# Bias rows carried inside the message weights, input 0 loaded in two halves, batch-norm constants computed on VectorE with a shared power, and new instruction orders

## The chip, the cores and the metric

The kernel runs on the 8 cores of one Trainium2 chip. Each core takes 4 of the 32 inputs and shares nothing with the others. The metric is the device time of the slowest core, in microseconds (us); lower is better.

## The reference

Two layers with residuals. x is 32 x 256 x 128 (inputs, nodes, features), adj is 32 x 256 x 256.

```python
h = relu(layernorm(x))
x = x + L0(h, adj)
h = relu(layernorm(x))
x = x + L1(h, adj)

def L0(x, mask):
    h = relu(bn1(conv1(x^T)))                       # kernel width 1
    x_conv = relu(bn2(conv2(h)) + x^T)^T            # kernel width 17
    s = x @ w_se^T + b_se                           # 3 columns
    A = exp(-|s_n - s_m|^2) * mask
    x_nmp = A @ relu(x @ w_msg^T + b_msg)
    r, z, n: GRU gates on [x_conv, x_nmp] and x
    return (1 - z) * n + z * x

def L1(x, adj):
    Xp = x @ W_a;  A = Xp @ Xp^T
    A = A / (mag_n * mag_m);  e = A if A >= 0 else -0.2 * A
    att = softmax(where(adj > 0, e, -9e15))
    return elu(att @ x + bias)
```

bn(h) is h * scale + (b - m * scale) with scale = g / sqrt(v + 1e-5).

## The kernel before

Every core holds everything in its on-chip memory. The four inputs b = 0..3 form two pairs k = 0, 1; conv2 and the distances work on a pair, the rest on one input. The five engines run program blocks whose order is written out by hand, one call per step; semaphores tie them together. Steps take the input or pair as argument, so `hT_(2)` is step hT of input 2.

The stages of one input:

- `moments1`, `rstd1_`, `xn1_`: statistics of the first layer norm on VectorE (lines 641, 645), variance plus epsilon and its power -0.5 on GpSimd, named POOL in the trace (lines 366, 369), normalized rows on VectorE (line 651).
- `hT_` transposes on TensorE (line 973), and `h_cols` takes the positive part into hT on ScalarE (line 211).
- `conv1` (line 979), then `c1_cols` (line 447) and the rounded even half `c1_hi` (line 454) on ScalarE, with the batch-norm scale and shift bn_s, bn_b.
- `messages` (lines 986, 989): first a product of bias_ones with bias_parts, which puts the bias on every row, then hT with the message and embedding weights (in `mids`). Line 986 needs bias_parts: the bias row and its rounding rest on partitions 0 and 32, made on VectorE by `split_bias` (lines 658, 661) from `bias_rows`, which a small DMA of ScalarE's queue loads (line 528, 2 rows of 132).
- conv2 (`terms`, line 1020) works with sums and differences of taps: `conv2_common`, `conv2_odd`, `conv2_even`. Each product is done in three terms of rounded numbers, HH, HL and LH: high parts, high weights with the rest of the data, and rest of the weights with high data. The high weights are rounded (`sums_rounded`, `odd_rounded`, `even_rounded`, line 208 on ScalarE or VectorE) and the rest subtracted (`sums_rest`, `odd_rest`, `even_rest`).
- distances (`embedding`, `lrT_`, `dist`, `exp_dist`), `nmp`, then the gates, each product in three terms (lines 962 to 964).
- second layer norm, `xp`, `scores`, `row_norms`, `leaky`, `scaled`, `masked`, `prob_`, `probT_`, `pv`, `u_exp_`, `u_neg_`, `elu_`, `result`, and a store of each input from SP's queue (line 342), in the order 0, 1, 2, 3, each when both halves of `result` of its input are there.

Batch-norm constants: `norm_consts` on POOL (lines 385 to 393), five small operations, one of them a power; it stands behind `rstd1_(1)`.

Loads: SP's queue has input 0, `mids` (line 345), four parts of the conv2 taps (line 347, tile `raw`), inputs 2 and 3, the transposed adjacency, gate weights and the rest. ScalarE's queue has input 1 (line 526), the small vectors with the conv1 weights, tile `smalls` (line 527), and the bias rows (line 528).

`warm(count, n)` issues that many products of the identity whose result nobody reads (line 968). A 32-bit product stands in the trace as two records of 128x128 each.

Of the kernel before, what the change touches and what calls it, by code (L numbers as in the profile page):

```python
# [11 lines left out]
T = G * NT  # L12
C = G * N
# [8 lines left out]
HH, HL, LH = range(3)  # L22
S = 3
# [6 lines left out]
SLOPE = -0.2  # L30
MASKED = 3.0e38
# [10 lines left out]
BANK_CONV1 = (0, 1, 5, 7)
BANK_MSG = (2, 3, 6, 4)
BANK_SIDES = (4, 7)
BANK_DIST = (4, 4, 7, 4)
BANK_NMP = (6, 3, 5, 0)
BANK_COMMON = (1, 2)
BANK_CONV2 = (0, 1)
BANK_R = (1, 3, 5, 0)
BANK_ZI = (7, 5, 3, 2)  # L50
BANK_GRU = (0, 5, 0, 5)
BANK_H2T = (5, 3, 1, 3)
BANK_XP = (5, 3, 1, 3)
BANK_SCORE = (5, 2, 3, 0, 1, 0, 3, 4)
BANK_IMAG = (5, 5, 1, 7)
BANK_PROB = (2, 5, 7, 4, 2, 7, 1, 3)
BANK_PV = (2, 5, 3, 4, 2, 7, 1, 3)

def build(nc, x, adj, adj_t, small, mid, bias_in, att_in, w_taps0, w_taps1, w_taps2, w_taps3, w_gates, out):
# [6 lines left out]
    with ctx:  # L66
# [21 lines left out]
        bias_rows = sb("bias_rows", [Q + 1, SE_EVEN])  # L88
# [4 lines left out]
        half, eps = sb("half", [P, NT]), sb("eps", [P, NT])  # L93
        bn_v, bn_r, bn_s, bn_m, bn_b = (sb(n, [P, 2]) for n in ("bn_v", "bn_r", "bn_s", "bn_m", "bn_b"))
# [14 lines left out]
        var1, rstd1 = each("var1", [P, NT]), each("rstd1", [P, NT])  # L109
# [16 lines left out]
        gw = r_t  # L126
        x1 = each("x1", [P, NT, D])
# [23 lines left out]
        def ps_rows(n):  # L151
# [4 lines left out]
        small_loaded, mid_loaded, bias_loaded, att_loaded, gate_loaded = (  # L156
            sem(n) for n in ("small_loaded", "mid_loaded", "bias_loaded", "att_loaded", "gate_loaded"))
# [34 lines left out]
        H2T_MM, H2T_DONE, XP_MM, XP_DONE = 1, 2, 3, 4  # L192
# [143 lines left out]
        def _(sp):  # L336
# [25 lines left out]
        def _(pool):  # L362
            def rstd1_(b):
                pool.wait_ge(mv1_done, b + 1)
                pool.wait_ge(eps_made, 1)
                pool.tensor_tensor(var1[b][:, :], mv1[b][:, :, 1], eps[:, :], ALU.add).then_inc(var1_done, 1)
                pool.wait_ge(var1_done, b + 1)
                pool.wait_ge(half_made, 1)
                pool.tensor_tensor(rstd1[b][:, :], var1[b][:, :], half[:, :], ALU.pow).then_inc(rstd1_done, 1)

            def rstd2_(b):
# [3 lines left out]
                pool.tensor_tensor(rstd2[b][:, :], var2[b][:, :], half[:, :], ALU.pow).then_inc(rstd2_done, 1)  # L375

            def imag_(b):
                pool.wait_ge(mag2_done, NT * (b + 1))
                pool.tensor_tensor(imag[b][:, :], mag2[b][:, :], half[:, :], ALU.pow).then_inc(imag_done, 1)

            def norm_consts():
                norm = {v: vecs[:, n:n + BN2_G + 1:BN2_G] for v, n in (("g", BN1_G), ("b", BN1_B), ("m", BN1_M), ("v", BN1_V))}
# [8 lines left out]
                pool.tensor_tensor(bn_m[:, :], bn_s[:, :], norm["m"], ALU.mult).then_inc(bn_step, 1)
                pool.wait_ge(bn_step, 4)
                pool.tensor_tensor(bn_b[:, :], norm["b"], bn_m[:, :], ALU.subtract).then_inc(norms_made, 1)

            def gate_consts():
# [7 lines left out]
                                   ALU.mult, ALU.add).then_inc(biases_made, 1)  # L403

# [37 lines left out]
        def _(act):  # L442
# [60 lines left out]

            def row_norms(b, t):
# [862 lines left out]
```

## Time and profile before

| | us |
|---|---|
| runs | 78.22, 78.83, 79.81 |
| median | 78.83 |
| profiled execution, its own time | 79.06 |
| span of its slowest core (core 1) | 77.2 |
| outside the span | 1.86 |
| spans of the other cores | 74.5 to 77.0 |

| engine, core 1 | busy us | share |
|---|---|---|
| TensorE (PE) | 67.7 | 88% |
| TensorE weight load (PEld) | 60.2 | 78% |
| VectorE (DVE) | 58.8 | 76% |
| ScalarE (ACT) | 45.2 | 59% |
| POOL | 15.1 | 20% |

A row of the timeline gives start, duration, engine, line, operation, tiles and shapes, and in brackets the idle time of its engine before it with the instruction that ended it. PEclk is TensorE's granted clock as a share of full speed, 1.00 for 2.4 GHz and 0.50 for 1.2 GHz. A DMA row ends with the time from issue to landing. Times are counted from the span's start.

### The profile page before, as it was taken

To read this page: it belongs to the slowest core of one execution; us is meant where nothing else is said; L and a number is where in the kernel's file an instruction comes from. 1 tells how busy PE (TensorE), PEld (TensorE's weight loads), DVE (VectorE), ACT (ScalarE), POOL (GpSimd) and SP (SyncE) were. 2 spreads that over 40 slices of the span, in tenths; PEclk is the share of its full clock that TensorE was granted. 3 is DMA by queue.
4 is the path that set the end of the run, shared out by engine and by line. 5 is a ranking of instruction groups with operands and counts; after the bars stand their busy time and mean duration, and the time that the engine had idled before them with its cause. 6 is when DMAs were issued, how large, how long until landed. Compare 5 with 4: busy or idle time off the path is not lost.

```text
span 77.2 us, 1598 instructions; the slowest of 8 cores (74.5 to 77.2 us)
## 1 busy us (share of the span) xinstructions
PE 67.7 (88%) x458; PEld 60.2 (78%) x458; DVE 58.8 (76%) x216; ACT 45.2 (59%) x129; POOL 15.1 (20%) x55
## 2 busy tenths in 40 slices
PE   2993499999999999999999999999999798879900
PEld 2992475999988789999998899999966378669700
DVE  3152980999999679945389299699899898999980
ACT  0600148990479951824388733056589799999810
POOL 5468500033500000000000006004007543210000
PEclk9999758999999999999999999999999999999999
DMA  0957999996000000000000000000000000000052
GB/s 1 257 82 222 329 332 306 314 298 239 19 0 0 0 0 0 4 8 0 0 0 0 0 0 8 0 0 0 0 0 4 0 0 0 0 0 8 30 173 69
DMA packets 2892, 5.22 MB, mean 68 GB/s; under 512 B 322, under 2 KB 1732, under 8 KB 2884
## 3 DMA queue, kind: packets, MB, share of 16 engines
q1 hardware_dynamic: 2592, 4.92, 21.8%
q10 hardware_dynamic: 292, 0.20, 0.9%
q14 instruction: 4, 0.03, 0.4%
q8 instruction: 4, 0.07, 0.4%
HBM read 4.60 MB, written 0.52 MB: 66 GB/s over the span
## 4 chain that ended last, share of the span: by engine, by line
PE 71%; ACT 11%; DMA 7%; DVE 4%; issue 2%; ACTq 1%; DVEq 0%
PE bank L1020 25%; DMA bias_rows<-bias_dram 7%; PE bank L964 6%; PE bank L963 6%; PE bank L962 5%; PE bank L1013 4%; ACT edge L517 3%; PE bank L989 3%; PE bank L1112 3%; PE bank L979 3%; PE bank L1116 3%; ACT xn L523 3%; PE bank L1005 2%; PE bank L973 2%; ACT adjT L507 2%
## 5 line engine op out<-in xcount | busy, mean ns | idle before, releaser
L373 POOL TENSOR_TENSOR var<-mv,eps 128x2 f32<-128x2 f32 x4 | 1.3, 328 | 35.7 <-DVE mv L757 35.7
L968 PE MATMUL bank<-ident 128*128 128x128 f32 x34 | 6.8, 368 | 1.5 <-POOL ident L407 1.5
L968 PEld LDWEIGHTS bank<-ident 128*128 128x128 f32 x34 | 6.3, 280 | 1.5 <-POOL ident L407 1.5
L211 ACT ACTIVATE hT<-bank 128x256 f32<-128x256 f32 x4 | 1.5, 382 | 9.2 <-PE bank L973 9.2
L1020 PE MATMUL bank<-cv_hi,c_wl 128*128 128x256 f32 x34 | 5.5, 295 | 0.0
L1020 PE MATMUL bank<-cv_hi,c_wh 128*128 128x256 f32 x34 | 5.4, 290 | 0.0
L1020 PE MATMUL bank<-cv_lo,c_wh 128*128 128x256 f32 x34 | 5.2, 290 | 0.0
L1137 PE MATMUL bank<-r_t,raw 128*128 128x128 f32 x32 | 4.9, 287 | 0.1
L1020 PEld LDWEIGHTS bank<-cv_hi,c_wl 128*128 128x128 f32 x34 | 4.6, 189 | 0.3
L1020 PEld LDWEIGHTS bank<-cv_hi,c_wh 128*128 128x128 f32 x34 | 4.6, 189 | 0.1
L1137 PEld LDWEIGHTS bank<-r_t,raw 128*128 128x128 f32 x32 | 4.3, 190 | 0.5 <-ACT raw L208 0.3
L1116 PE MATMUL bank<-z_t 128*128 128x256 f32 x16 | 4.2, 386 | 0.5 <-ACT z_t L208 0.5
L1020 PEld LDWEIGHTS bank<-cv_lo,c_wh 128*128 128x128 f32 x34 | 4.4, 189 | 0.1
L473 ACT ACTIVATE n_hi<-bank 128x256 fp32r<-128x256 f32 x4 | 1.5, 385 | 4.8 <-PE bank L1013 4.8
L517 ACT ACTIVATE edge<-edge,rmin 128x256 f32<-128x256 f32 x8 | 4.1, 521 | 0.0
L1013 PE MATMUL bank<-edge,msg 128*128 128x256 f32 x16 | 4.1, 379 | 0.0
L973 PE MATMUL bank<-ident,xn 128*128 128x128 f32 x8 | 2.1, 353 | 2.3 <-DVE xn L651 2.3
L777 DVE SCALAR_TENSOR_TENSOR edge<-bank,imag,edge 128x256 f32<-128x256 f32 x8 | 3.7, 480 | 0.4 <-PE bank L1122 0.4
L1020 PE MATMUL bank<-cv_hi,c_sh 128*128 128x256 f32 x18 | 3.9, 309 | 0.0
L962 PE MATMUL bank<-h_hi,g_wh 128*128 128x256 f32 x12 | 3.8, 318 | 0.0
L258 DVE TENSOR_TENSOR edge<-edge,adjT 128x512 f32<-128x512 f32 x4 | 2.7, 681 | 1.4 <-ACT edge L469 1.4
L1116 PEld LDWEIGHTS bank<-z_t 128*128 128x128 f32 x16 | 2.7, 190 | 1.2 <-ACT z_t L208 0.9
(153 smaller groups left out, 224.9 us busy)
## 6 DMA issues: line engine op xcount, KB each, us to landing
adjT<-adj_t_dram SPq DMA_DIRECT2D x2, 512.0 KB, 9.9
adj_in<-adj_dram SPq DMA_DIRECT2D x2, 512.0 KB, 12.2
raw<-w_taps_dram SPq DMA_DIRECT2D x3, 256.0 KB, 6.7
g_w<-w_gates_dram SPq DMA_DIRECT2D x1, 576.0 KB, 10.2
out_dram<-msg SPq DMA_DIRECT2D x4, 128.0 KB, 1.7
x_in<-x_dram SPq DMA_DIRECT2D x3, 128.0 KB, 7.1
raw<-w_taps_dram SPq DMA_DIRECT2D x1, 320.0 KB, 6.4
mids<-mid_dram SPq DMA_DIRECT2D x1, 130.0 KB, 3.0
```

Source lines behind the costliest of these rows:

```text
L258: eng.tensor_tensor(edge[b][:, :, :], edge[b][:, :, :], adjT[k][:, g * NT:(g + 1) * NT, :], ALU.mult).then_inc(edge_done[b], 1)
L517: act.activation(att[b][:, t, :], att[b][:, t, :], ACT.Exp, scale=-1.0, bias=rmin[b][:, t:t + 1], accum_out=rsum[b][:, t:t + 1]).then_inc( ...
L777: dve.scalar_tensor_tensor(att[b][:, t, :], ps_cols(BANK_IMAG[b]), imag[b][:, t:t + 1], att[b][:, t, :], ALU.mult, ALU.mult).then_inc(an_d ...
L962: pe.matmul(out, w_hi, v_hi, start=start, stop=False, skip_group_check=shared)
L963: pe.matmul(out, w_hi, v_lo, start=False, stop=False, skip_group_check=shared)
L964: return pe.matmul(out, w_lo, v_hi, start=False, stop=stop, skip_group_check=shared)
L968: pe.matmul(bank[:, n, 0:P], ident[:, :], ident[:, :], start=True, stop=True)
L973: last = pe.transpose(bank[:, BANK_HT[b], t * P:(t + 1) * P], xn1[b][:, t, :], ident[:, :])
L1013: last = pe.matmul(ps_cols(BANK_NMP[b]), msg[b][:, m, :], edge[b][:, m, :], start=(m == 0), stop=(m == NT - 1))
L1020: last = pe.matmul(out, (w_lo if term == LH else w_hi)[:, m, :], (v_lo if term == HL else v_hi)[:, :, of], start=(start and n == 0), stop= ...
L1116: pe.matmul(ps_cols(BANK_SCORE[NT * b + t]), xpT[b][:, t * P:(t + 1) * P], xpT[b][:, :], start=True, stop=True).then_inc(score_mm, 1)
L1137: last = pe.matmul(bank[:, BANK_PV[NT * b + t], 0:D], probT[b][:, m, t * P:(t + 1) * P], h2b[b][:, m, :], start=(m == 0), stop=(m == NT - 1))
```

## The change

- The bias rows come as 132 more columns of `mids`, in rows 0 and 32; their own DMA and tile are gone. `split_bias` rounds all 33 rows in one operation and waits for `mids`.
- Input 0 is loaded in halves of 64 partitions, the first by SP's queue and the second by ScalarE's, ahead of input 1. The small vectors are issued third there, where the bias rows were.
- `norm_consts` moves from POOL to VectorE. bn's variance plus epsilon (`norm_vars`, VectorE) goes into two further columns of var1 of input 1, and POOL's power of that input has four columns. POOL loses the five operations of the constants; VectorE gains four, `norm_vars` and the three of `norm_consts`.
- bank numbers, and the orders of all engines' calls, are new. Eleven warm products start the kernel, not thirteen, none stands between hT(0) and hT(1), and four single ones stand elsewhere.
- Code for inputs in `LATE` and `JOINT` is added and not used, as both are empty.

```diff
-BANK_HT = (0, 1, 4, 7)
+BANK_HT = (0, 0, 4, 1)
...
-        bias_rows = sb("bias_rows", [Q + 1, SE_EVEN])
+        bias_rows = mids[0:Q + 1, W_BIAS:W_BIAS + SE_EVEN]
...
-            load_x(0)
+            sp.dma_start(x_in[0][0:64, :, :], x[0][0:64]).then_inc(x_loaded[0], 16)
             sp.dma_start(mids[:, :], mid).then_inc(mid_loaded, 16)
...
+                if b == NORMS_WITH:
+                    pool.wait_ge(bn_step, 1)
+                width = NT + 2 if b == NORMS_WITH else NT
+                pool.tensor_tensor(rstd1[b][:, 0:width], var1[b][:, 0:width], half[:, 0:width],
+                                   ALU.pow).then_inc(rstd1_done, 1)
...
             rstd1_(0)
             rstd1_(1)
-            norm_consts()
+            rstd1_(2)
             gate_consts()
-            rstd1_(2)
...
+            act.dma_start(x_in[0][64:128, :, :], x[0][64:128]).then_inc(x_loaded[0], 16)
             act.dma_start(x_in[1][:, :, :], x[1]).then_inc(x_loaded[1], 16)
             act.dma_start(smalls[:, :], small).then_inc(small_loaded, 16)
-            act.dma_start(bias_rows[0:Q + 1:Q, :], bias_in.broadcast_to([2, SE_EVEN])).then_inc(bias_loaded, 16)
...
-                dve.wait_ge(x_loaded[b], 16)
+                dve.wait_ge(x_loaded[b], X_PARTS[b] * 16)
...
+            def norm_vars():
+                dve.wait_ge(small_loaded, 16)
+                dve.tensor_scalar(var1[NORMS_WITH][:, NT:NT + 2], norm["v"], 1.0, BN_EPS,
+                                  ALU.mult, ALU.add).then_inc(bn_step, 1)
+
+            def norm_consts():
+                dve.wait_ge(rstd1_done, NORMS_WITH + 1)
+                dve.tensor_tensor(bn_s[:, :], rstd1[NORMS_WITH][:, NT:NT + 2], norm["g"], ALU.mult).then_inc(bn_step, 1)
+                dve.wait_ge(bn_step, 2)
+                dve.tensor_tensor(bn_m[:, :], bn_s[:, :], norm["m"], ALU.mult).then_inc(bn_step, 1)
+                dve.wait_ge(bn_step, 3)
+                dve.tensor_tensor(bn_b[:, :], norm["b"], bn_m[:, :], ALU.subtract).then_inc(norms_made, 1)
...
             def split_bias():
-                dve.wait_ge(bias_loaded, 16)
-                for row in (0, Q):
-                    last = dve.tensor_copy(bias_parts[row:row + 1, :], bias_rows[row:row + 1, :])
-                last.then_inc(bias_split, 1)
+                dve.wait_ge(mid_loaded, 16)
+                dve.tensor_copy(bias_parts[:, :], bias_rows).then_inc(bias_split, 1)
...
             moments1(0)
             moments1(1)
-            split_bias()
+            norm_vars()
             xn1_(0)
             xn1_(1)
+            norm_consts()
+            h_rounded(dve, 0)
+            split_bias()
             tap_sums(0)
...
-            warm(13, 0)
+            warm(11, 0)
             hT_(0)
-            warm(2, 1)
+            pe.wait_ge(hT_done[0], 1)
             hT_(1)
```

VectorE at the start, before: the end of the statistics of input 1 (mv11), the bias, and the normalized rows of input 0 (xn10).

```order
L645 BN_AGGR mv11<-stat11 128x2 [waits stat1_done]
L645 BN_AGGR mv11<-stat11 128x2
L658 CAST bias_parts<-bias_rows 1x132 [waits bias_loaded]
L658 CAST bias_parts<-bias_rows 1x132
L661 TENSOR_TENSOR bias_parts<-bias_rows,bias_parts 1x132 [waits bias_split]
L651 TENSOR_SCALAR xn10<-x_in0,mv10,rstd10 128x128 [waits rstd1_done]
```

The same place now, where the last name counts the input (xn10 and xn11 are xn1 of inputs 0 and 1, var11 is var1 of input 1).

```order
L663 BN_AGGR mv11<-stat11 128x2 [waits stat1_done]
L663 BN_AGGR mv11<-stat11 128x2
L677 TENSOR_SCALAR var11<-smalls 128x2 [waits small_loaded]
L669 TENSOR_SCALAR xn10<-x_in0,mv10,rstd10 128x128 [waits rstd1_done]
L669 TENSOR_SCALAR xn10<-x_in0,mv10,rstd10 128x128
L669 TENSOR_SCALAR xn11<-x_in1,mv11,rstd11 128x128 [waits rstd1_done]
```

The wait ahead of xn10 is for the small vectors and no longer for the bias rows, and one operation stands there where three stood.

ScalarE from the first eviction to the weights' rounding, before (c10 and cv_hi0 belong to pair 0, c2_wh and c2_sh are the rounded taps and sums).

```order
L211 ACTIVATE hT1<-bank 128x256
L208 ACTIVATE h_hi0<-hT0 128x256
L447 ACTIVATE c10<-bank,bn_b,bn_s 128x256 x2
L454 ACTIVATE cv_hi0<-bank,bn_b,bn_s 128x128 x2
L208 ACTIVATE c2_wh<-raw 128x4x128
L208 ACTIVATE cv_hi0<-c1_d0 128x4x129
L208 ACTIVATE c2_wh<-raw 128x5x128
```

And now.

```order
L221 ACTIVATE hT1<-bank 128x256
L457 ACTIVATE c10<-bank,bn_b,bn_s 128x256
L464 ACTIVATE cv_hi0<-bank,bn_b,bn_s 128x128
L457 ACTIVATE c10<-bank,bn_b,bn_s 128x256
L464 ACTIVATE cv_hi0<-bank,bn_b,bn_s 128x128
L218 ACTIVATE c2_sh<-c2_s 128x384
L218 ACTIVATE c2_sh<-c2_s 128x256
L218 ACTIVATE c2_wh<-raw 128x4x128
L218 ACTIVATE c2_wh<-raw 128x5x128
```

The rounding of h of input 0 and of the differences (cv_hi0 from c1_d0) moves to VectorE, and the rounding of the first two parts of the sums (c2_sh) comes from there.

VectorE at the end, before (msg is the output of an input, xn its last operand; x2 counts equal rows).

```order
L293 TENSOR_TENSOR msg0<-xn10,x10 128x128
L790 RECIPROCAL rinv3<-rsum3 128x1
L798 SCALAR_TENSOR_TENSOR xn12<-bank,rinv2,xn12 128x128
L794 TENSOR_SCALAR xn12<-xn12 128x128
L790 RECIPROCAL rinv3<-rsum3 128x1
L293 TENSOR_TENSOR msg1<-xn11,x11 128x128
L798 SCALAR_TENSOR_TENSOR xn12<-bank,rinv2,xn12 128x128
L794 TENSOR_SCALAR xn13<-xn13 128x128
L293 TENSOR_TENSOR msg2<-xn12,x12 128x128 x2
L794 TENSOR_SCALAR xn13<-xn13 128x128
L798 SCALAR_TENSOR_TENSOR xn13<-bank,rinv3,xn13 128x128 x2
L293 TENSOR_TENSOR msg3<-xn13,x13 128x128 x2
```

And now.

```order
L853 TENSOR_SCALAR xn13<-xn13 128x128
L303 TENSOR_TENSOR msg0<-xn10,x10 128x128
L857 SCALAR_TENSOR_TENSOR xn13<-bank,rinv3,xn13 128x128
L853 TENSOR_SCALAR xn13<-xn13 128x128
L303 TENSOR_TENSOR msg2<-xn12,x12 128x128
L857 SCALAR_TENSOR_TENSOR xn13<-bank,rinv3,xn13 128x128
L303 TENSOR_TENSOR msg3<-xn13,x13 128x128 x2
```

The second half of the output of input 0 (the first row of the piece before, the second of the piece now) stood fourteen operations ahead of the end and stands six ahead of it.

## Rows read from the trace of the kernel before

**Rows 1.** Cores: span and mean granted TensorE clock.

```profile
core 0: 77.0 us, clock 0.977
core 1: 77.2 us, clock 0.976
...
core 3: 74.7 us, clock 1.000
core 4: 75.9 us, clock 0.996
...
core 6: 77.0 us, clock 0.978
```

**Rows 2.** Timeline of core 3, from the first transpose to conv2.

```profile
7.42 0.44 PE L973 MATMUL bank<-ident,xn 128*128 128x128 f32 x2
...
7.89 0.38 ACT L211 ACTIVATE hT<-bank 128x256 f32<-128x256 f32 x1 [4.00 <-PE bank L973]
...
11.43 0.61 PE L1020 MATMUL bank<-cv_hi,c_sh 128*128 128x256 f32 x3
```

**Rows 3.** Timeline, the first transpose of core 4 and of core 6.

```profile
8.74 0.44 PE L973 MATMUL bank<-ident,xn 128*128 128x128 f32 x2 [1.48 <-DVE xn L651]
...
8.64 0.44 PE L973 MATMUL bank<-ident,xn 128*128 128x128 f32 x2 [1.94 <-DVE xn L651]
```

**Rows 4.** Timeline of core 1, from the inputs' statistics to conv2.

```profile
4.65 0.71 POOL L369 TENSOR_TENSOR rstd<-var,half 128x2 f32<-128x2 f32 x1
4.70 0.25 DVE L645 BATCH_NORM_AGGREGATE mv<-stat 128x2 f32<-128x6 f32 x2
...
7.21 0.48 DVE L658 CAST bias_parts<-bias_rows 1x132 fp32r<-1x132 f32 x2 [2.27 <-DMA bias_rows<-bias_dram]
...
8.06 1.12 DVE L651 TENSOR_SCALAR xn<-x_in,mv,rstd 128x128 f32<-128x128 f32 x4
...
8.72 0.69 PE L973 MATMUL bank<-ident,xn 128*128 128x128 f32 x2 [2.28 <-DVE xn L651]
...
13.99 0.62 PE L1020 MATMUL bank<-cv_hi,c_sh 128*128 128x256 f32 x3
```

**Rows 5.** Windows of core 1: PE, PEld, DVE, ACT, POOL busy, PEclk, DMA, GB/s.

```profile
10.00:12.00 2.00, 2.00 (x8) 1.32 (x6) 1.23 (x4) 1.11 (x3) 0.00 (x0) 0.50 1.01 334
...
14.24:56.14 41.90, 41.90 (x318) 39.54 (x318) 34.16 (x110) 23.84 (x57) 4.48 (x8) 1.00 0.11 35
56.14:72.00 15.86, 14.09 (x86) 10.71 (x84) 14.91 (x65) 15.28 (x60) 4.69 (x8) 1.00 0.01 2
```

**Rows 6.** Waits of core 1, and the first DMA of its chain.

```profile
DVE bias_parts L658 <- DMA bias_rows<-bias_dram: 2.3, 1, 2.3
...
1.65 5.54 DMA bias_rows<-bias_dram
```

**Rows 7.** DMA issues with us to landing: two of core 1, one of core 7.

```profile
raw<-w_taps_dram SPq DMA_DIRECT2D x1, 320.0 KB, 6.4
...
smalls<-small_dram ACTq DMA_DIRECT2D x1, 71.0 KB, 3.2
...
smalls<-small_dram ACTq DMA_DIRECT2D x1, 71.0 KB, 5.1
```

**Rows 8.** Groups by form, core 1, ScalarE and POOL: count, busy us, mean ns.

```profile
L447 ACT ACTIVATE c<-bank,bn_b,bn_s 128x256 f32<-128x256 f32 x4 | 2.3, 568 | 0.4 <-PE bank L979 0.4
...
L208 ACT ACTIVATE c_wh<-raw 128x512 fp32r<-128x512 f32 x3 | 1.9, 622 | 0.0
...
L454 ACT ACTIVATE cv_hi<-bank,bn_b,bn_s 128x128 fp32r<-128x128 f32 x4 | 1.7, 454 | 0.0
...
L208 ACT ACTIVATE c_wh<-raw 128x640 fp32r<-128x640 f32 x1 | 0.7, 720 | 0.0
...
L389 POOL TENSOR_TENSOR bn_s<-bn_r,smalls 128x2 f32<-128x2 f32 x1 | 0.2, 196 | 0.1
```

**Rows 9.** Line 342 of core 1, the stores: ns min/median/max, first and last start us.

```profile
L342 SPq DMA_DIRECT2D out_dram<-msg x4: 332/338/347, 72.3 to 75.0; - x4
```

More of the change, by code:

```diff
@@ L12 @@
 T = G * NT
+LATE = ()
+JOINT = ()
 C = G * N
@@ L30 @@
 SLOPE = -0.2
+NORMS_WITH = 1
 MASKED = 3.0e38
@@ L37, with build @@
 NSMALL = NVEC + D
-W_MSG, W_A, NMID = 0, SE_EVEN, SE_EVEN + D
-BANK_HT = (0, 1, 4, 7)
[L42 to L59, printed above, removed]
+W_MSG, W_A, W_BIAS, NMID = 0, SE_EVEN, SE_EVEN + D, 2 * SE_EVEN + D
+BANK_HT = (0, 0, 4, 1)
+BANK_CONV1 = (1, 0, 5, 6)
+BANK_MSG = (2, 1, 4, 2)
+BANK_SIDES = (1, 6)
+BANK_DIST = (6, 1, 0, 3)
+BANK_NMP = (5, 0, 1, 1)
+BANK_COMMON = (0, 4)
+BANK_CONV2 = (3, 0)
+BANK_R = (1, 5, 2, 1)
+BANK_ZI = (7, 2, 3, 4)
+BANK_GRU = (1, 4, 1, 0)
+BANK_H2T = (2, 2, 3, 2)
+BANK_XP = (3, 2, 3, 2)
+BANK_SCORE = (3, 4, 2, 1, 3, 7, 2, 7)
+BANK_IMAG = (7, 4, 4, 1)
+BANK_RROW = (0, 0, 0, 0)
+BANK_PROB = (1, 3, 3, 0, 2, 7, 5, 0)
+BANK_PV = (1, 5, 3, 0, 2, 7, 5, 0)
+def build(nc, x, adj, adj_t, small, mid, att_in, w_taps0, w_taps1, w_taps2, w_taps3, w_gates, out):
     fp32 = mybir.dt.float32
@@ L1169, in _ @@
-            lrT_(0)
-            conv2_common(0, 2, LH)
-            conv1(2)
-            conv2_common(0, 2, HH)
-            messages(2)
-            hT_(3)
-            conv2_common(0, 1, LH)
-            dist(0)
+            conv2_odd(0, 1, HL)
+            conv2_even(0, 0, HL)
+            pe.wait_ge(msg_done[1], 1)
+            lrT_(0)
+            conv2_common(0, 3, HH)
+            hT_(2)
+            conv2_common(0, 3, HL)
+            conv2_odd(0, 0, HL)
+            messages(2)
+            conv1(2)
@@ new lines, in _ @@
+            conv2_odd(0, 0, LH)
+            conv2_common(0, 2, HL)
+            pe.wait_ge(lrT_done, 1)
+            hT_(3)
+            conv2_even(0, 1, HH)
+            dist(0)
+            conv2_common(0, 2, HH)
+            pe.wait_ge(msg_done[0], 1)
+            messages(3)
+            dist(1)
+            pe.wait_ge(ed_done, 1)
+            conv1(3)
+            conv2_common(0, 2, LH)
+            conv2_common(0, 1, HL)
+            pe.wait_ge(ed_done, 2)
+            gate_r_h(0)
+            gate_hn(0)
@@ new lines, in _ @@
+            conv2_common(0, 1, LH)
+            pe.wait_ge(c1_done, 3)
+            nmp(0)
+            conv2_even(0, 0, LH)
+            pe.wait_ge(msg_done[2], 1)
+            conv2_common(1, 0, HH)
+            pe.wait_ge(msg_done[3], 1)
+            gate_hn(1)
+            conv2_common(0, 0, LH)
+            conv2_common(0, 3, LH)
+            conv2_common(1, 2, LH)
+            gate_z_h(0)
+            pe.wait_ge(c1_done, 4)
+            lrT_(1)
+            gate_z_h(1)
+            conv2_common(1, 2, HH)
@@ L1236, in _ @@
-            gate_hn(3)
+            conv2_common(1, 2, HL)
+            pe.wait_ge(n_lo_done, 2)
+            dist(2)
+            conv2_common(1, 1, HL)
+            gate_z_n(1)
+            gate_in_n(1)
+            conv2_common(1, 1, HH)
+            pe.wait_ge(ed_done, 3)
+            conv2_odd(1, 0, HH)
+            conv2_common(1, 0, LH)
+            pe.wait_ge(c2_done, 2)
+            dist(3)
+            gate_r_c(0)
+            gate_z_n(0)
+            gate_r_n(1)
+            gate_in_c(0)
```

556 lines of the change are left out of this document (298 added, 258 removed).

## The prediction

> **What bounds the kernel now.** I read the cores first, since the slowest sets the time. Spans go from 74.7 us (core 3) to 77.2 (core 1) for the same program, and cores 1 and 6 of [rows 1] have a mean clock of 0.976 and 0.978 (core 0 with 77.0 us has 0.977) where cores 4 and 3 have 0.996 and 1.000. The trace of several cores then says what the difference is. The first transpose (TensorE, line 973) starts at 7.42 us on core 3 [rows 2], at 8.74 on core 4, 8.64 on core 6 [rows 3] and 8.72 on core 1 [rows 4]. Span less that start is 67.3 on core 3, 67.2 on core 4, and 68.4 and 68.5 on cores 6 and 1. So everything behind the first transpose is rigid: 67.2 us, plus 1.2 to 1.3 where the clock fell. The fall can be told by the idle time ahead of the transpose: core 4 idled 1.48 us and kept its clock, core 6 idled 1.94 [rows 3] and core 1 idled 2.28 [rows 4], and core 1's granted clock is 0.50, the lower of the two levels (1.2 GHz), from 10 to 12 us [rows 5].
>
> The waits and the chain of core 1 name what holds the transpose back: VectorE stands 2.3 us at the bias rows (line 658), whose DMA is 5.54 us of the chain [rows 6]. The timeline agrees: rstd of input 0 is ready at 4.65 + 0.71 = 5.36, VectorE is free at 4.95, but the bias copy stands ahead of xn(0) in its queue and starts at 7.21 [rows 4]. From 14.24 to 56.14 TensorE is busy for all 41.90 us; from 56.14 to 72.00 ScalarE is, for 15.28 of 15.86 [rows 5].
>
> **The start, part by part.** The bias DMA and the copy of its two rows leave the way of xn(0). In their place stands `norm_vars`, one 128x2 operation that waits for the small vectors. Their DMA landed 3.2 us after its issue on core 1 and 5.1 us after on core 7 [rows 7]; the issue moves from 1.17 to 1.65, behind half of input 0, so by the same latencies it lands between 4.9 and 6.8. A bound from the other side is the bias transfer itself, issued at 1.65 and landed at 7.19 [rows 6]. I take 6.2 for the core that comes last: nearer to core 7's latency, since the slowest of eight counts. Nothing in between pulls below 5.36, where rstd(0) is ready. From there to the transpose: `norm_vars` about 0.2 (POOL's 128x2 operations take 0.20 [rows 8]), then 0.66 from the start of xn to the transpose (8.06 to 8.72 [rows 4]). That gives a transpose at 7.05 against 8.72: **-1.7 us**, with -0.9 for a landing at 7.0 and -2.7 for one at 5.36.
>
> What is queued behind `norm_vars` is xn(0), xn(1) and the constants; POOL's power of input 1, widened from two columns to four, waits for it too (another 0.7 us, then xn(1) at 7.15). xn(0) is 0.56 of the 1.12 us for both [rows 4], so xn(1) is late by some 0.2 and its transpose could start at 7.8; the new wait for hT(0) lets it go at 7.9 anyway (0.47 from the transpose to the eviction and 0.38 for that, 7.42 to 7.89 and 8.27 in [rows 2]).
>
> Clock: 11 warm products in place of 13 remove four of the 26 records. Core 1's end at 8.72 - 2.28 = 6.44 [rows 4] becomes 6.0, so the idle time is about 1.05 us where 1.48 kept the clock. No fall: from transpose to the first conv2 product takes 11.43 - 7.42 = 4.01 us as on core 3 [rows 2], not 13.99 - 8.72 = 5.27 as on core 1 [rows 4]: **-1.26**. Cost if the cover is gone: the same 1.26 back.
>
> Splitting input 0 over both queues I cost at zero. VectorE is past the statistics of both inputs at 4.95 [rows 4], before the small vectors. Bounds: input 0 earlier has no use here; input 1 and the small vectors 0.48 later, which is in the sum above. The Trainium skill, "DMA: Bandwidth & Descriptors", Rules for kernel authors, speaks against this edit: two transfers to disjoint partition halves are not worth making, since both halves are spread over the same 16 engines. By that rule input 0 lands no sooner and the sum stays. The same page says there that a copy whose outermost dimension is under 16 keeps to at most that many engines; by it the two bias rows rode on two engines, while the small vectors, with 128 rows, ride on all, and need not be as late.
>
> The weights grow by 132 columns, 128 x 132 x 4 = 66 KB, at the 334 GB/s of [rows 5] 0.2 us more for each load behind them. Taps 0 landed 6.4 us after their issue [rows 7], at 8.0. Conv2 starts at about 11.4 in the new kernel, on core 3 at 11.43 now [rows 2] without a stall. Zero, at most 0.2.
>
> The power shared by the constants: three operations go off POOL, three small ones onto VectorE (0.2 each), ready about 1.1 us behind the transpose; conv1(0) is through at 1.7. Zero.
>
> **The chain to conv2.** Row by row with core 3's times, counted from the first transpose: hT(0) evicted at 0.85, hT(1) transposed from 0.87, conv1(0) at 1.1, conv1(1) at 1.7, messages(0) from 2.15 to 3.1, messages(1) to 4.05, a warm product, conv2 at 4.3. ScalarE beside it: c1 and its rounded half for both inputs (pace 0.46 and 0.34; busy 0.57 and 0.45 [rows 8]) from 1.8 to 3.4, and now the sums' rounding (384 columns, between 0.38 for 256 [rows 2] and 0.62 for 512 [rows 8]), done at 3.9. So 4.3 for 4.01: **+0.3**. Then ScalarE has the rounding of sums 1, odd 0, even 0, odd 1, even 1 in a row, 0.62 to 0.72 each [rows 8]; TensorE needs them at 4.6, 5.2, 5.7, 6.3 and 6.8, and they are ready at 4.4, 5.0, 5.7, 6.3, 6.8. That fits with nothing to spare: **+0.1**, between 0 and 1.0 if each comes 0.2 late.
>
> **Middle and tail.** The number of products between conv2's start and the last gate is the same, and TensorE has no gap there: 41.9 us before and after, lower bound. In the tail the same instructions are reordered. ScalarE is idle for 0.58 of 15.86 us, VectorE for 0.95 [rows 5], so a better order can give at most about 0.6, a worse one can cost as much; I take zero. Stores: the store of input 0 now waits for `result(0,1)`, six VectorE operations ahead of the end. The four stores are issued at 72.3 to 75.0, 0.34 each [rows 9]; with the first at about 73.6 of core 1's time instead, three issues of 0.34 are through before the last is due at 75.0. Zero, up to 0.3 if they pile up.
>
> **Sum.** -1.7 - 1.26 + 0.3 + 0.1 = -2.5 us on the profiled execution's 79.06, so 76.5. The median of the runs, 78.83, lies 0.2 below that execution: **76.3 us**, ratio 0.968.
>
> **Rivals.**
> 1. *The small vectors take the place of the bias rows, and the kernel is slower.* The bias rows were issued at 1.65 and came at 7.19 among the taps' packets; the small vectors now have that slot. Place: VectorE at `norm_vars`. If they land at 8.0, with taps 0, the transpose is at 8.85, the idle time is 2.8, the clock falls, and conv2 starts at 8.85 + 4.3 + 1.3 = 14.45 + 0.2 for a slow hT(1): 0.7 later than 13.99. Time 79.5. It decides from a landing at 7.4. For it: 7.19 on core 1 [rows 6] and 5.1 us of latency on core 7 [rows 7]. Against: 71 KB in 128 rows landed 3.2 us after issue on core 1 [rows 7].
> 2. *The clock falls all the same* on one core, through a landing near 7.0 or the new stop between hT(0) and hT(1). Place: 9 to 12 us. 76.3 + 1.3 = 77.6. For it: cores 0, 1 and 6 have the lower mean clock now [rows 1]. Against: 1.48 us was harmless [rows 3].
> 3. *The new orders of ScalarE and VectorE starve conv2*: each rounding 0.2 late, and once more in the second half. 76.3 + 1.0 = 77.3. For it: the fit above has no slack. Against: with the orders of before, TensorE had no gap in 42 us [rows 5].
> 4. *The tail's order also pays*: the 0.6 of ScalarE's idle time, and the small vectors at 5.7. 75.2.
> 5. *The bias wait was not the last to end*: mids or inputs hold the transpose anyway. Then nothing comes of the start and the chain's 0.4 is added: 79.2. Against: VectorE's queue is empty from 4.95 [rows 4].
>
> **How the numbers follow.** Forecast 0.47; rival 4 0.14, rival 2 0.17, rival 3 0.12, rival 1 0.07, rival 5 0.03. 2% is 1.6 us, about what a measurement of this kernel can tell from no change, so faster ends at 77.25: it takes 0.44 of the forecast, 0.14 of rival 4, 0.04 each of rivals 2 and 3, so 0.66. Slower begins at 80.4: the far part of rival 1 (landing after 8.5, or joined with 3), 0.04. Same: 0.30. Range: 75.0 (rival 4 with 0.2 to spare) to 78.0 (rival 2 with 0.4 on top) leaves out rival 1, rival 5 and a little of the rest.
>
> **What would show it.** In the new profile: VectorE waits for the small vectors' DMA, or for nothing, ahead of xn, and no longer for bias rows; first transpose between 6.0 and 7.6 on all cores; granted clock 1.00 on each core from 8 to 14 us; conv2 4.3 us behind the first transpose; TensorE busy for 41.9 us from there but for some tenths; 21 us from the last gate to the end. Wrong if a core's clock is 0.50 there, if the small vectors land past 7.4, or if TensorE shows gaps on rounded taps that sum to over 1 us.

## The result, and the profile after

The changed kernel takes 84.04 us in the median (83.50 to 84.42, 4 runs), the kernel before 79.32 beside it (78.22 to 80.26). Ratio 1.071 [1.060, 1.081]: 7.1% slower. Ratios leave out slow runs, in which the cores of one die were over 1% longer at a lower clock or the time was over 1.5% above the fastest of the same kernel, among them the profiled one of 83.50 us shown below, so the ratio isn't that of the two medians. On another chip, with six runs, it was 1.0775 [1.0744, 1.0806].

The cores after:

```profile
core 0: 81.0 us, clock 0.945
core 1: 80.8 us, clock 0.945
core 2: 80.9 us, clock 0.934
core 3: 81.1 us, clock 0.934
core 4: 79.5 us, clock 0.999
core 5: 80.3 us, clock 0.948
core 6: 81.6 us, clock 0.936
core 7: 79.3 us, clock 0.957
```

Before, cores 2, 3 and 4 kept 0.996 or more; now six of eight are under 0.95. The length of conv1's four products tells more than the mean: before, it was 1.33 or 1.34 us on five cores and 1.84 to 1.97 on cores 0, 1 and 6, and now it is 1.96 or 1.97 on all eight. The slowest core's timeline, to lay beside [rows 4]:

```profile
0.73 0.57 ACTq L546 DMA_DIRECT2D x_in<-x_dram  x1
...
1.34 0.83 ACTq L547 DMA_DIRECT2D x_in<-x_dram  x1
...
2.20 0.45 ACTq L548 DMA_DIRECT2D smalls<-small_dram  x1
...
3.29 0.49 DVE L659 BATCH_NORM_STATS2 stat<-x_in 128x6 f32<-128x128 f32 x2 [1.84 <-DMA x_in<-x_dram]
...
6.64 0.49 DVE L659 BATCH_NORM_STATS2 stat<-x_in 128x6 f32<-128x128 f32 x2 [2.58 <-DMA x_in<-x_dram]
...
8.52 0.17 DVE L677 TENSOR_SCALAR var<-smalls 128x2 f32<-128x2 f32 x1 [1.11 <-DMA smalls<-small_dram]
...
8.60 0.60 DVE L669 TENSOR_SCALAR xn<-x_in,mv,rstd 128x128 f32<-128x128 f32 x2
8.86 1.01 POOL L384 TENSOR_TENSOR rstd<-var,half 128x4 f32<-128x4 f32 x1 [1.18 <-DVE var L677]
9.25 0.44 PE L1045 MATMUL bank<-ident,xn 128*128 128x128 f32 x2 [2.74 <-DVE xn L669]
...
9.91 0.60 DVE L669 TENSOR_SCALAR xn<-x_in,mv,rstd 128x128 f32<-128x128 f32 x2 [0.71 <-POOL rstd L384]
...
10.65 0.66 PE L1045 MATMUL bank<-ident,xn 128*128 128x128 f32 x2 [0.97 <-DVE xn L669]
11.11 1.96 PE L1051 MATMUL bank<-hT,smalls 128*128 128x256 f32 x4
...
16.52 1.41 PE L1092 MATMUL bank<-cv_hi,c_sh 128*128 128x256 f32 x5
```

The bias wait is gone, as the change says. But the small vectors are issued at 2.20 and used at 8.52, and VectorE's queue stands behind them. POOL's four-column power waits for the same operation and takes 1.01 us (0.71 for two columns in [rows 4]), so the second transpose is 1.40 behind the first. TensorE idles 2.74 and then 0.97, with one transpose of 0.44 between.

Its DMA issues, with us to landing (compare [rows 7], where the small vectors took 3.2 and 5.1):

```profile
mids<-mid_dram SPq DMA_DIRECT2D x1, 196.0 KB, 3.0
x_in<-x_dram ACTq DMA_DIRECT2D x1, 128.0 KB, 5.3
...
smalls<-small_dram ACTq DMA_DIRECT2D x1, 71.0 KB, 6.3
x_in<-x_dram SPq DMA_DIRECT2D x1, 64.0 KB, 2.2
x_in<-x_dram ACTq DMA_DIRECT2D x1, 64.0 KB, 2.5
```

On all eight cores the small vectors take 5.6 to 6.6 us and input 1 4.9 to 6.2. Before, input 1 took 2.6 to 3.5. The windows of the same core (columns as [rows 5]):

```profile
8.00:12.00 4.00, 1.78 (x7) 1.17 (x7) 2.63 (x13) 0.77 (x2) 1.01 (x1) 0.72 0.97 296
12.00:16.00 4.00, 4.00 (x12) 2.66 (x12) 2.39 (x8) 3.79 (x9) 0.00 (x0) 0.50 0.98 327
16.00:17.50 1.50, 1.50 (x9) 1.50 (x8) 1.02 (x4) 1.50 (x5) 0.00 (x0) 0.50 1.00 317
17.50:60.00 42.50, 42.50 (x313) 40.30 (x312) 33.01 (x107) 20.18 (x50) 4.90 (x12) 0.97 0.05 12
```

After the idle time TensorE runs at the lower level, 1.2 GHz, through conv1, the messages and into conv2. Behind that it is busy for all 42.5 us. The chain, as [rows 6]:

```profile
2.20 6.30 DMA smalls<-small_dram
8.87 1.01 POOL rstd L384
9.91 0.61 DVE xn L669 x2
```

The slowest cores (1 before, 6 after) differ by 4.4 us of span. The first transpose is at 9.25 for 8.72 (+0.5), from there to conv2 it is 7.27 for 5.27 (+2.0), and from conv2 to the end 65.1 for 63.2 (+1.9).

### The profile page after: what moved, and what is told of

It reads as the page before. It is cut to its first block, busy times and chain, and to the rows that moved or that the text cites. A ratio compares the mean times of both kernels' runs of the same rounds, so it can differ in the third digit from the quotient of the medians.

```text
span 81.6 us, 1593 instructions; the slowest of 8 cores (79.3 to 81.6 us)
## 1 busy us (share of the span) xinstructions
PE 71.0 (87%) x454; PEld 63.0 (77%) x454; DVE 59.3 (73%) x220; ACT 44.2 (54%) x127; POOL 14.3 (18%) x50
## 4 chain that ended last, share of the span: by engine, by line
PE 70%; ACT 12%; DMA 8%; DVE 2%; issue 2%; ACTq 2%; POOL 1%; DVEq 0%; POOLq 0%
PE bank L1092 25%; DMA smalls<-small_dram 8%; PE bank L1034 6%; PE bank L1035 5%; PE bank L1036 5%; PE bank L1061 4%; PE bank L1085 4%; ACT edge L531 4%; PE bank L1051 3%; PE bank L1232 3%; PE bank L1228 2%; ACT xn L537 2%; PE bank L1077 2%; PE bank L1058 2%; ACT adjT L521 2%
## 5 line engine op out<-in xcount | busy, mean ns | idle before, releaser
L1253 PE MATMUL bank<-r_t,raw 128*128 128x128 f32 x32 | 5.4, 290 | 0.8 <-ACT raw L218 0.7
L1092 PEld LDWEIGHTS bank<-cv_hi,c_wh 128*128 128x128 f32 x34 | 5.3, 224 | 0.0
L659 DVE BATCH_NORM_STATS2 stat<-x_in 128x6 f32<-128x128 f32 x8 | 1.9, 284 | 4.4 <-DMA x_in<-x_dram 4.4
L479 ACT ACTIVATE edge<-bank 128x512 f32<-128x512 f32 x4 | 2.4, 596 | 3.7 <-PE bank L1077 3.7
L1045 PEld LDWEIGHTS bank<-ident,xn 128*128 128x128 f32 x8 | 1.0, 157 | 4.2 <-DVE xn L669 3.0
L1092 PE MATMUL bank<-cv_lo,c_sh 128*128 128x256 f32 x18 | 4.0, 316 | 0.0
```

The lines of the kernel that those rows point to most:

```text
L1045: last = pe.transpose(bank[:, BANK_HT[b], t * P:(t + 1) * P], xn1[b][:, t, :], ident[:, :])
L1092: last = pe.matmul(out, (w_lo if term == LH else w_hi)[:, m, :], (v_lo if term == HL else v_hi)[:, :, of], start=(start and n == 0), stop= ...
L1253: last = pe.matmul(bank[:, BANK_PV[NT * b + t], 0:D], probT[b][:, m, t * P:(t + 1) * P], h2b[b][:, m, :], start=(m == 0), stop=(m == NT - 1))
```

## The experiments

Three theories stood at first. **L:** loads land late because of the extra copy at the start, and the clock falls after the wait. **N:** the wait for the small vectors ahead of the normalized rows costs it, wherever the loads stand. **O:** the new orders cost it. The pieces of edits below leave out what follows from them, such as the counts of waits. Every ratio is to the kernel before on the same chip.

**1. Input 0 whole again in the changed kernel.**

```diff
-            sp.dma_start(x_in[0][0:64, :, :], x[0][0:64]).then_inc(x_loaded[0], 16)
+            load_x(0)
...
-            act.dma_start(x_in[0][64:128, :, :], x[0][64:128]).then_inc(x_loaded[0], 16)
```

> The changed kernel with input 0 whole on SP's queue again; ScalarE's queue has input 1 and the small vectors, as before, and nothing third. Theory L (the extra piece on ScalarE's queue pushes input 1 and the small vectors back): both land at 3.5 to 4.5 us as in the kernel before, the first transpose starts near 6.2, the clock holds on most cores, and 84.0 falls to 76 to 78. Theory N (the wait for the small vectors ahead of the normalized rows is at fault, wherever the loads stand): they still come at 6 or later, 80 to 82. Theory O (the new orders cost the time): 82 to 84 with an early transpose.

The four runs were 76.92, 80.02, 80.33 and 81.62 us against 77.19. One of them lies in the range of theory L; in each of the other three one or two cores had a clock of 0.935 to 0.953, and theory L hadn't foreseen that. In the execution of 80.02 us seven cores had spans of 74.0 to 75.2, core 6 had 78.1. The small vectors landed after 3.3 to 4.9 us, the first transpose was at 5.67 to 6.78 and conv2 at 10.56 to 11.52, except on core 6:

```profile
6.78 0.44 PE L1044 MATMUL bank<-ident,xn 128*128 128x128 f32 x2 [0.58 <-DVE xn L668]
8.18 0.41 PE L1044 MATMUL bank<-ident,xn 128*128 128x128 f32 x2 [0.97 <-DVE xn L668]
8.43 1.92 PE L1050 MATMUL bank<-hT,smalls 128*128 128x256 f32 x4
```

There idle times of 0.58 and 0.97 were enough for the lower level (conv1 1.92 us; 1.40 on core 4, which idled 0.46 and 0.97 and kept its clock). With a whole input 0 the fastest run is back at the kernel before, so the halves carry most of the loss; what is left in the other runs is the clock of one or two cores.

**2. The constants on POOL again, halves kept.** `norm_vars` no longer stands ahead of xn(0).

```diff
-            norm_vars()
             xn1_(0)
             xn1_(1)
-            norm_consts()
...
+            pool_norm_consts()
```

> The changed kernel with the constants back on POOL with a power of their own, so nothing on VectorE waits for the small vectors ahead of the normalized rows; the loads stay as changed. Theory N: the transpose of input 0 no longer waits for 8.5 and starts at 7.8 or earlier (VectorE still stops at the statistics of input 1, which lands at 6.6 to 7.5); 82 to 83. Theory L: little is won, since input 1 and the small vectors, which conv1 also needs, are still late; 82.5 to 84. Theory O: 84.

81.98 us, ratio 1.058 [1.050, 1.066]. The first transposes came back to 6.66 to 7.75, but input 1 still took 4.0 to 5.1 us and the small vectors 5.6 to 6.5. The wait moved to the second transpose (7.96 to 9.05) and to conv1, which needs the small vectors too; conv2 began at 12.66 to 14.92, and core 0's clock was 0.50 from 8 to 16 us. The time is just under the ranges of theories L and N: taking the constants out of VectorE's way gave one to two per cent, and the late loads cost the rest all the same.

**3. The kernel before, with the halves alone.**

```diff
-            load_x(0)
+            sp.dma_start(x_in[0][0:64, :, :], x[0][0:64]).then_inc(x_loaded[0], 16)
...
+            act.dma_start(x_in[0][64:128, :, :], x[0][64:128]).then_inc(x_loaded[0], 16)
             act.dma_start(x_in[1][:, :, :], x[1]).then_inc(x_loaded[1], 16)
```

> The kernel before with one edit: input 0 in halves over both queues, input 1 second, small vectors third, bias rows fourth on ScalarE's queue. Theory L: input 1 lands at 6.6 or later and the bias rows at 8 or later, the first transpose moves from 8.7 to 9.5 or later, the clock falls on nearly all cores; 81 to 83. Theory O: no change, 79.

82.71 us, ratio 1.072 [1.064, 1.080]: this one edit, on the old kernel, costs what the whole change costs. The transposes stand behind input 1 and then the bias rows, now fourth on ScalarE's queue: 8.90 to 9.98, after up to 3.65 us of idle time. The length of that time doesn't settle the clock by itself. Core 5 idled 1.73 us and conv1 took 1.86, but core 6 kept its clock:

```profile
9.61 0.44 PE L974 MATMUL bank<-ident,xn 128*128 128x128 f32 x2 [3.48 <-DVE xn L652]
...
10.61 1.33 PE L980 MATMUL bank<-hT,smalls 128*128 128x256 f32 x4
```

**4. The kernel before, with only the bias rows among the message weights**, and their rounding behind the normalized rows.

```diff
-            act.dma_start(bias_rows[0:Q + 1:Q, :], bias_in.broadcast_to([2, SE_EVEN])).then_inc(bias_loaded, 16)
...
-            split_bias()
             xn1_(0)
             xn1_(1)
+            split_bias()
```

> The kernel before with the bias rows among the message weights and their rounding behind the normalized rows of inputs 0 and 1; loads otherwise, constants and orders as before. If the start is what the recorded prediction took it for, the first transpose moves from 8.7 to about 6.1, the clock holds, and the time is 75.5 to 77. If the clock or a later load takes the gain back: 78 to 79.

76.43 us, ratio 0.989 [0.980, 0.998]. First transposes at 6.01 to 7.22, conv2 at 10.35 to 11.40, clocks 0.986 to 1.000. The bias wait was worth taking away, by about 1%. How much of that the new place of the rounding would give with the bias rows' own copy kept was not tried.

**5 and 6. The change with a whole input 0 and the clock held** (13 warm products at the start, two calls more between the transposes), **and the same with the constants on POOL**, which leaves the bias rows, the new orders and the bank numbers.

```diff
-            warm(11, 0)
+            warm(13, 0)
             hT_(0)
+            warm(2, 1)
```

> Input 0 whole as in the run of that name, and TensorE's warm products as before: thirteen at the start and two between the transposes of inputs 0 and 1 (the wait for the eviction stays behind them). Theory W (what was left of the loss in some runs of whole input 0 is a clock that falls for want of work around the two transposes): the clock of all cores stays near 1.00, no run over 78, 76 to 77. Theory G (the 0.7 to 1.0 us gap between the transposes is too long all the same): some cores still fall, median 78 to 80.

> The same with the constants back on POOL: what is left of the change is the bias rows among the message weights, the bank numbers and the new orders. Beside the bias-in-mids edit of the kernel before (76.4 on this scale, 0.990 of before) it gives the price of the orders alone. Theory L (loads are everything): 76 to 76.8, ratio 0.98 to 1.00. Theory O: the orders cost 1 us or more, 77.5 or over.

77.55 us, ratio 1.004 [1.002, 1.006], and 77.26, 0.999 [0.996, 1.003]. The fifth is over its forecast of 76 to 77, and the sixth lies between its two. In nine of the fifth's ten runs, and in all twelve of experiment 14, no core's clock was under 0.983, so the warm products cure what the first experiment showed. The tenth run took 84.02 us, with 0.82 on cores 4 and 5. All of the change but the halves loses what the bias rows gained: 1.0% with the orders, 0.5% more with the shared power. In the traces the orders show in two places. From the first transpose to conv2 the sixth takes 4.42 to 4.67 us where the fourth takes 3.95 to 4.34, and from there to the end 63.3 to 63.7 where most cores of the fourth take 63.1 to 63.3.

**7 and 8. The fourth kernel with halves of 64 partitions, and with halves of 128 partitions x 512 bytes.**

```diff
+            sp.dma_start(x_in[0][:, 0, :], x[0][:, 0, :]).then_inc(x_loaded[0], 16)
...
+            act.dma_start(x_in[0][:, 1, :], x[0][:, 1, :]).then_inc(x_loaded[0], 16)
```

> The kernel before with the bias rows in the message weights (rounded behind the normalized rows) and input 0 in halves of 64 partitions over both queues, the small vectors third; no bias transfer is left. Theory L in the form that one more copy ahead of input 1 delays everything behind it: input 1 lands at 6 or later, VectorE stops at its statistics in front of the normalized rows of input 0, transpose at 7.5 or later, 79 to 82. If the delay in the halves run before came from the bias rows behind it alone: 76 to 77.

> The same, but input 0 is cut along its rows of nodes, so that each half has all 128 partitions with 512 bytes each, over the same two queues. If the number of copies ahead of input 1 is what delays it: as the run with 64-partition halves, within 0.5 us. If it is the 64 partitions: input 1 lands by 4.5 and the time is 76 to 77.

Ratios 1.012 [1.008, 1.016] and 1.014 [1.004, 1.023]. In both the small vectors took 5.8 to 6.7 us and input 1 4.0 to 5.6. So it isn't the 64 partitions. The seventh kernel was forecast at 79 to 82 us and took 78.8 in the median, a little less. The same halves cost 2.3% here and 7.2% in the third experiment, where xn(0) also waits for the last copy of the queue.

**9. The changed kernel, its clock held by 23 warm products and four more between the transposes.**

```diff
-            warm(11, 0)
+            warm(23, 0)
             hT_(0)
+            warm(4, 1)
```

> The changed kernel with its halves and its constants as they are, 23 in place of 11 warm products ahead of the first transposes and 4 more between the first and the second pair, so that TensorE doesn't stand idle while it waits. Loads, roundings and waits stay, so the small vectors still land 5.6 to 6.6 us after their issue and the first transpose is still at 8.6 to 9.6. If the lost time is the late start and the slower clock together, the clock's share comes back: most cores show 0.98 or more, the chain from the first transpose to conv2 takes 5 to 6 us and not 6.2 to 7.3, and the time is 79.5 to 81.5 against 84.0 of the changed kernel (ratio to the kernel before 1.02 to 1.05). If the late loads alone make it (the clock is incidental), it stays at 83 or more. If the clock alone makes it, it comes to 77.5 or less.

80.04 us, ratio 1.037 [1.034, 1.041]. Core 6, timeline and windows:

```profile
8.65 0.17 DVE L677 TENSOR_SCALAR var<-smalls 128x2 f32<-128x2 f32 x1 [1.97 <-DMA smalls<-small_dram]
9.38 0.44 PE L1045 MATMUL bank<-ident,xn 128*128 128x128 f32 x2 [0.86 <-DVE xn L669]
...
10.79 0.41 PE L1045 MATMUL bank<-ident,xn 128*128 128x128 f32 x2
...
14.33 0.85 PE L1092 MATMUL bank<-cv_hi,c_sh 128*128 128x256 f32 x5
```

```profile
8.00:12.00 4.00, 2.93 (x20) 2.21 (x19) 2.50 (x13) 1.10 (x3) 1.01 (x1) 1.00 0.98 300
12.00:16.00 4.00, 4.00 (x28) 3.28 (x28) 3.60 (x13) 4.00 (x10) 0.00 (x0) 1.00 1.00 313
```

The wait is as long as before (transpose at 9.38), but the chain to conv2 takes 4.95 us and not 7.27 (4.6 to 5.0 over the cores, a little under the expected 5 to 6), and the rest 63.8, not 65.1. Against the fifth kernel, the clock is about half of the loss and the late loads the other half.

**10. The fourth kernel with one 8 KB copy, used by nothing, first on ScalarE's queue.**

```diff
+            act.dma_start(extra[:, :], small[:, 0:16]).then_inc(extra_loaded, 16)
             act.dma_start(x_in[1][:, :, :], x[1]).then_inc(x_loaded[1], 16)
```

> The kernel before with the bias rows among the message weights (76.43 when it was run), and one more copy of 8 KB (128 rows of 64 bytes, used by nothing) ahead of input 1 on ScalarE's queue. Input 0 stays whole on SyncE's queue. If the number of copies ahead on this queue is what made input 1 and the small vectors late, and not the bytes of the halves, it repeats the two kernels with halves: input 1 lands 4 to 5.5 us after its issue and the small vectors 5.5 to 6.7 after theirs, conv2 begins about 1 us later than without the copy, ratio 1.00 to 1.02. If it is the halves' bytes or the split itself, input 1 lands 2.6 to 3.2 after its issue, the small vectors 3.3 to 4.9, and the ratio stays at 0.98 to 0.995.

Ratio 1.008 [1.004, 1.012]. The DMA issues of core 0:

```profile
mids<-mid_dram SPq DMA_DIRECT2D x1, 196.0 KB, 4.6
x_in<-x_dram ACTq DMA_DIRECT2D x1, 128.0 KB, 4.7
smalls<-small_dram ACTq DMA_DIRECT2D x1, 71.0 KB, 6.1
extra<-small_dram ACTq DMA_DIRECT2D x1, 8.0 KB, 3.1
```

Over the cores input 1 takes 3.8 to 5.0 and the small vectors 6.1 to 6.9. Eight kilobytes did what 64 did. A copy ahead counts, and its bytes do not. It also puts off the issue of those behind it, input 1 from 0.72 to 1.15 us and the small vectors from 1.15 to 1.64. Whether the place or the later moment makes them slow isn't separated, as no run issued a copy later in the same place.

**11. The fourth kernel with both halves on SyncE's queue.**

```diff
-            load_x(0)
+            sp.dma_start(x_in[0][0:64, :, :], x[0][0:64]).then_inc(x_loaded[0], 16)
+            sp.dma_start(x_in[0][64:128, :, :], x[0][64:128]).then_inc(x_loaded[0], 16)
             sp.dma_start(mids[:, :], mid).then_inc(mid_loaded, 16)
```

> The same kernel (bias rows among the message weights, everything else as before) with input 0 in two halves of 64 partitions, both on SyncE's queue, ahead of the message weights. The number of copies at the start is that of the kernels with halves, but ScalarE's queue holds only input 1 and the small vectors. If a copy more on the same queue is what counts, input 1 and the small vectors land as with the whole input (2.6 to 3.2 and 3.3 to 4.9 us after their issue), the message weights somewhat later, and the ratio is 0.985 to 1.00. If the count over both queues is what counts, the small vectors land 5.5 us or more after their issue and the ratio is 1.01 or more.

Ratio 1.004 [1.001, 1.008], a touch above the first theory's range. Input 1 takes 2.1 to 2.5 us and the small vectors 2.1 to 3.3, the fastest of any run. So one more copy on SyncE's queue does ScalarE's no harm. The message weights are also issued later here, at 1.95, which may be why these two copies are faster still. What I had not reckoned with is that input 0 itself pays: its second half, second on the queue, was issued at 1.33 and its statistics began only at 5.40 on core 0, and the transposes were at 7.36 to 8.39.

**12. The fourth kernel again.**

> The kernel of the fourth experiment again, in more rounds and on the chip of the three kernels beside it: the bias rows' columns among the message weights, nothing else changed. Expected at 0.98 to 0.998 of the kernel before, so that the other parts of the change have all to be left out for a gain. If its first result was chance, the ratio is 1.00 or above.

76.23 us, ratio 0.990 [0.985, 0.994], as expected. Core 0's DMA issues, to lay beside experiment 10:

```profile
mids<-mid_dram SPq DMA_DIRECT2D x1, 196.0 KB, 4.1
x_in<-x_dram ACTq DMA_DIRECT2D x1, 128.0 KB, 3.0
smalls<-small_dram ACTq DMA_DIRECT2D x1, 71.0 KB, 4.4
```

**13, 14 and 15. The price of the orders, and the change on one chip with its parts.** The fifth kernel with the output that the first store waits for moved forward; the fifth kernel as it was; the changed kernel again.

```diff
             elu_(1, 1)
+            result(dve, 0, 1)
             result(dve, 1, 0)
...
             u_neg_(3, 0)
-            result(dve, 0, 1)
```

> The fifth experiment's kernel (the change with a whole input 0 and more warm products) with one VectorE operation moved: the second half of the output of input 0, for which the first store waits, stands before the first half of input 1's output again and not behind the third input's. If the price of the new orders is the four stores leaving in one heap (issued within 1.8 us, 348 to 452 ns each, landing after 2.3 in the median, where the old order spreads them over 3.0 us, 338 ns each, landing after 1.8), the first store starts about 1.5 us earlier, the last is issued no later than before, and the span falls by 0.5 to 1.0 us against the fifth kernel's beside it: ratio to the kernel before 0.990 to 0.997. If the heap costs nothing and the orders lose elsewhere, the ratio is that of the kernel beside it, 1.00 to 1.006.

> The fifth experiment's kernel again, unchanged, to stand beside the one with the early result on the same chip. Expected at 1.002 to 1.006 of the kernel before, with the stores issued within 1.8 us, and 0.5 to 1.0 us above the kernel with the early result if the heap of stores is the price.

> The changed kernel again, on the chip of the kernels beside it. Against the fifth kernel it has the halves of input 0 and the fewer warm products; if these two are worth 3.3 per cent (late small vectors) and 3.3 per cent (clock), it stands at 1.06 to 1.08 of the kernel before, with most cores' clock at 0.93 to 0.96. A ratio of 1.04 or less would say that the first result held something of its chip.

Ratios 0.999 [0.996, 1.002], 1.002 [1.000, 1.004] and 1.078 [1.074, 1.081]. The stores of core 6 in the first, and in the second:

```profile
L352 SPq DMA_DIRECT2D out_dram<-msg x4: 332/338/348, 69.8 to 73.1; - x4
```

```profile
L352 SPq DMA_DIRECT2D out_dram<-msg x4: 348/437/447, 72.4 to 73.8; - x4
```

These rows give the time to issue a store (ns, min/median/max) and the first and last start. The heap is gone, but the time moved by only 0.2%, with intervals that overlap, where I had expected 0.5 to 1.0 us. From conv2's start to the end each core takes 63.2 to 63.3 us and not 63.4 to 63.9. The changed kernel's 1.078 is inside its forecast.

## Why the prediction was wrong

**The failed step** is "splitting input 0 over both queues I cost at zero", with input 1 and the small vectors "0.48 later". I moved the issue by one place and kept its latency. But the latency grows with the copy ahead: the small vectors went from second to third on ScalarE's queue, and their time to landing went from between 3.2 and 5.1 us to between 5.6 and 6.6. The trace of before had a row that warned of this. The third copy on that queue was the bias rows, 5.54 us for 1 KB [rows 6]. I used it as the outer bound and chose 6.2 for the landing "nearer to core 7's latency"; it was 8.5 on core 6. Of these 2.3 us, 0.55 are the issue, at 2.20 and not at 1.65, and the rest is latency. Experiments 7, 8 and 10 show the delay with the bias wait gone and three kinds of copy ahead.

**Rival 1** named the mechanism and its point of decision (a landing past 7.4), and got 0.07 and 79.5 us where 84.0 came. Its transpose, 8.85, was 0.4 early. Two sizes were short. Its chain from transpose to conv2 was 5.8 with the fall; measured 7.27. With the clock held it was 4.95, since xn(1) stands behind POOL's power of 1.01 us and the second transpose is 1.40 and not 0.87 behind the first. And it let the clock's cost end at 1.3 us, as [rows 1 to 5] have it. Here the lower level held past 17.5 us, into conv2. The change from 84.04 to 80.04 with the clock held, by ratios 1.071 or 1.078 to 1.037, puts the clock at 2.6 to 3.1 us on a kernel of 77.

**First transpose -1.7:** missed, +0.5. The bias wait was real and its removal pays (experiments 4 and 12: -0.8 us), but VectorE's queue got a later wait in its place. Experiment 4 has the start that I forecast, first transposes at 6.0 to 7.2 and no fall in its trace, and at 76.4 us it is also near the 76.3. That is only 1% under the kernel before, since on those chips that kernel takes 77.2 where no core's clock falls.

**No fall of the clock, -1.26:** missed, conv1 ran at the lower level on all eight cores. The eleven warm products ended at 6.51 on core 6 and not at 6.0. The bound of 1.48 us of idle time [rows 3] wasn't one either: in experiment 1, with fewer warm products, a core fell after 0.58 and 0.97 in sequence, and in experiment 3 a core kept its clock after 3.48.

**Chain +0.3:** a little short, 4.42 us on core 0 of experiment 5 against 4.3 forecast, and 3.95 with the old orders on core 0 of experiment 12. On three cores of experiment 5 it is 4.94 or 4.95, as the second transpose waits for POOL's longer power.

**Roundings +0.1, and rival 3:** TensorE has no idle time ahead of a product of conv2 in the new kernel. The mechanism did not occur.

**Tail zero, stores "up to 0.3 if they pile up":** they piled up, and spreading them gave 0.2 us, within the noise. That is inside the bound. The new orders as a whole cost 1.0% (experiments 4, 6 and 12), and where the part behind conv2 beyond the stores comes from is open.

**The halves rule.** By the Trainium skill, "DMA: Bandwidth & Descriptors", Rules for kernel authors, input 0 was to land no sooner for being split. On core 6 its statistics begin at 3.29 and before at 3.71, on core 1 at 4.07 and 3.52: no steady gain, so the trace agrees. My use of the other rule there, that few rows keep to few engines, misled me: I took it as a reason why the small vectors "need not be as late" as the bias rows. In third place their 128 rows took 5.6 to 6.6 us, where the two rows had taken 4.2 to 5.6.

**The sum.** In per cent of the kernel before: bias rows among the weights -1.0; new orders +1.0; shared power about +0.4; late loads +3.3 (experiment 9 against 5); clock +3.3 to +4.0. Together 7.0 to 7.7 for 7.1 and 7.8. Each term is the step from one kernel to the next in a row that ends at the changed one, so they add up by construction. In another order of the edits the same part can have another price, as the halves' 2.3 and 7.2% show. The rows come from several chips, so each is good to some tenths.

The best version is the kernel before with the bias rows among the message weights, rounded behind the normalized rows, and nothing else: 76.23 us.

## What to carry to other kernels

When a copy moves back by a place in its queue, give it at least the latency of the copy that stood in that place, and count every copy put ahead, however small. Ask then who needs it first; a wait that ends a microsecond later ahead of TensorE's first work can be paid again in the clock, and more warm products to fill the wait gave that half back here (experiment 9). Split an edit list and time the smallest useful part: here one of five edits gained 1% and another cost seven.

## What the runs showed of the hardware

**Place in the queue.** ScalarE's queue, us from issue to landing over all cores and traces. Input 1 takes 2.1 to 3.8 in first place and 3.8 to 6.2 in second. The small vectors take 2.1 to 5.8 in second place and 5.5 to 6.9 in third. The bias rows, 1 KB in two rows, took 4.2 to 5.6 in third place before.

**A lull.** In the kernels of before and after the DMA engines move little for about 1 us between 4 and 5.5. On core 6, the half microseconds from 4.0 on have 51, 52 and 222 GB/s before and 93, 5 and 6 after. Packets of ScalarE's queue (q10) on core 6 before, from 3 to 4 and from 6 to 7 us, as packets, MB and share of the 16 engines' time:

```profile
q10 hardware_dynamic: 152, 0.08, 33.0%
...
q10 hardware_dynamic: 4, 0.00, 0.5%
```

And after:

```profile
q10 hardware_dynamic: 112, 0.10, 62.5%
...
q10 hardware_dynamic: 117, 0.06, 22.4%
```

Before, the queue has next to nothing left to move after the lull. After, input 1 and the small vectors are still under way, and land behind it. But the lull doesn't explain the late copies by itself: core 0 of experiment 10 moved 259 GB/s from 4.0 to 5.5, had its weak stretch from 3 to 4 (113 GB/s), and its small vectors took 6.1 us all the same. What makes the lull is open; nothing was tried on it.

**Issue times on ScalarE's queue.** A half of 64 partitions took 0.56 to 0.58 us to issue, and a whole input or a half of 128 partitions, first on the queue, 0.38 to 0.41. Input 1 took 0.71 to 0.84 behind a half of 64 partitions and 0.46 behind one of 128.

**The clock's record.** A window of core 4 after, and its conv1 in the timeline:

```profile
9.00:14.00 5.00, 3.72 (x10) 2.07 (x11) 3.02 (x14) 2.25 (x6) 1.01 (x1) 1.00 1.04 320
```

```profile
11.42 1.97 PE L1051 MATMUL bank<-hT,smalls 128*128 128x256 f32 x4
```

The column says 1.00, yet conv1 takes 1.97 us, as on core 6 at 0.50 (1.96), and not 1.40 as on all cores of experiment 5. Durations are the surer sign.
